# Folding a feed-forward's butterfly stages into its weights: at the start, or spread over token mixing, attention and GpSimd's later steps

## The chip, the core and the metric

The kernel runs on one core of one Trainium2 chip. The core has five engines with instruction queues of their own: TensorE (matrix products, transposes), VectorE, ScalarE, GpSimd (all three for work by element) and SyncE, which here only issues transfers. They work on SBUF, TensorE writes to PSUM (eight banks of 128 x 512 float32), and semaphores order them. The metric is the device time in microseconds of one execution, as a median over runs.

## The reference

A block in three parts on 16 images with 256 tokens of 256 features, and 32 text tokens for each. All is float32.

```
# 1. token mixing, per image: x is (64, 256, 4)
q, k, v = (einsum(x, W) + b for W, b in ...)          # 4 groups of 64 features
ek  = exp(k)
y   = sigmoid(q) * (exp(w_bias * mask) @ (ek * v)) / (exp(w_bias * mask) @ ek)
h   = layernorm(y @ out_w + out_b + x) * ln_g + ln_b
h   = concat(h, txt)                                  # 288 tokens per image
# 2. causal attention, 16 heads of 16
h   = h + attention(layernorm(h)) @ Wo + bo
# 3. feed-forward through two butterflies
u   = layernorm(h) @ W_exp + b_exp                    # 256 -> 1024
u   = gelu(butterfly(u, up_weights) + up_bias)        # 10 stages
y   = butterfly(u, down_weights) @ W_con + b_con + down_bias
h   = h + y
```

A stage of `butterfly` pairs each feature i with i + 2^stage and gives both new values as sums of the two old ones, weighted by coefficients of their own.

## The kernel before, in words

`build` makes four phases, and `run_phases` writes the instructions of each engine phase after phase: `prepare`, `mix_tokens`, `attend`, `feed_forward`. Nothing but semaphores ties the engines, so a phase of one engine may run while another engine is still in the phase before.

**Preparing.** Both butterflies are linear, so they are folded into `W_exp` (with its bias: 257 columns) and `W_con`, and the feed-forward itself is two products. A folded matrix has 1024 rows, as 8 blocks of 128 partitions. Of the 10 stages 7 stay within a block: `multiply_paths` makes from a table of coefficients the 128 x 128 matrix of each block (six elementwise products over a table of 2032 columns, each twice as wide as the one before), and TensorE multiplies with it (`through_block`, 8 products). The other 3 stages combine whole blocks: for each of the 8 blocks ScalarE makes `cross`, the partner block times a coefficient of its partition (L307), and VectorE adds the own block times its coefficient (`scalar_tensor_tensor`, L372). Such a pair is called a unit here: 2 matrices x 3 stages x 8 blocks = 48 units, ordered by the semaphores `crossed` and `folded`; `cross` has 4 slots, so that ScalarE is at most four units ahead. The stages' order is dn 0, dn 1, up 0, dn 2, up 1, up 2. Behind them TensorE multiplies the down matrix by its blocks and transposes the up matrix (L409), and both are split in a high part, rounded to the reduced float32 that TensorE takes (`fp32r`), and a low part with the rest, `w_dn` and `w_up`. Every product of two such numbers is three matmuls (`split_product`, L109 to L111: high*high, high*low, low*high). GpSimd splits the other weights in the same way (`split`, L441 the high part, L443 the low), `w_out` ahead of `x_lo` of batch 0, and the four attention weights behind it.

**Mixing.** 16 batches (images) in steps; in step s each engine takes batch s - lag for each part of its work, given by `turn.batch(lag)`. So batch 0 passes TensorE in steps 1 (k, v), 2 (q, numerator and denominator) and 4 (output product). In one step TensorE does the output product of batch s-4 (waits for `y_hi` and `y_lo`), q of s-2, k and v of s-1 (starts with L692), numerator and denominator of s-2. ScalarE: `x_hi`, `ek`, `eq`, `y_hi` (L597). VectorE: `den`, `rec`, `y` of s-3, the residual and its moments of s-4, `ekv` of s-1 (L657). GpSimd: three elementwise operations for the residual and the layernorm, `x_lo` (L535), `y_lo` (L759), moments. Mixing's ScalarE, TensorE and the first `x` loads stand behind the whole of `prepare` in their queues: TensorE asks that `dn_lo` has reached 2. Text tokens are normalised in ScalarE's step 10 (`TXT_AT`), which needs GpSimd's `rn_txt`.

**Attention.** 16 batches again, with lags up to 4. Per step TensorE transposes the normed tokens (`turn_xn`, L977), projects q and k, makes scores twice (once for the row maxima, once for the exponentials) and weighs the values, woven by a list `ORDER` of 30 places, in which m0 to m11 are the scores for the maxima. VectorE takes the maxima (L1142) and at the end of the step `split_maxima` writes them as three bf16 parts (L1171 to L1182); behind that comes `xt_lo` (L885) of the next batch, on which the projections wait. GpSimd adds a bias row to the residual (L1420; for batch 0 also twice to the text, L1416) at a step's start and makes 16 causal selects (L1449), one for each head, behind ScalarE's exponentials.

**Feed-forward.** 9 steps of 512 tokens: product, gelu, product; it reads `w_up`, `w_dn` and `b_gelu`.

## Time and profile before

| | us |
|---|---|
| median of 3 runs | 818.54 (816.07 to 818.59) |
| profiled execution | 814.33 |
| its span, first to last instruction | 812.6 |
| TensorE busy in matmuls | 719.6 (89%) |
| VectorE busy | 610.0 (75%) |
| ScalarE busy | 408.4 (50%) |
| GpSimd busy | 373.2 (46%) |
| mean granted clock of TensorE | 0.969 of full |

Times are counted from the span's first instruction. An engine is busy while an instruction of it runs; waits are not counted. The granted clock is the share of its full rate (2.4 GHz) at which TensorE was let run. The shares are means over four phases that differ: which engine sets the pace has to be read phase by phase.

### The profile page before, as it was taken

The page shows a single profiled execution, that of the slowest core. Times are in us where ns is not written, and L with a number is a line of the kernel's source. Part 1 is how long each engine was busy: PE and PEld are TensorE (multiplying, and loading weights), DVE is VectorE, ACT ScalarE, POOL GpSimd, SP SyncE. Part 2 cuts the span into 40 slices and gives each one's busy share as a digit, 9 for nine tenths or more (in the row PEclk, how much of TensorE's full clock was granted, in tenths as well). Part 3 has the DMA queues.
Part 4 walks back from the last instruction along what each step waited for, and adds up shares of the span by engine and source line. Part 5 has one row for each costly group of instructions (what it writes and reads, how often), then busy time and mean ns, then how long its engine had stood idle before and what let it go on. Part 6 is the DMA issues. An engine that isn't in the chain of part 4 may idle for free.

```text
span 812.6 us, 18072 instructions
## 1 busy us (share of the span) xinstructions
PE 719.6 (89%) x6488; PEld 589.9 (73%) x6488; DVE 610.0 (75%) x2020; ACT 408.4 (50%) x809; POOL 373.2 (46%) x647
## 2 busy tenths in 40 slices
PE   2379999986899999999999999987899999999994
PEld 2268888876666667777767677764698889888884
DVE  7948989987799888888889888884456665656652
ACT  4723444343366776666666776655433333333321
POOL 3356999986165554444545554434322221022200
PEclk9789999997899999999999999999999999999998
DMA  7412222103533333332223333300000000000000
GB/s 250 149 52 65 67 66 65 41 25 90 147 84 87 95 97 97 91 89 69 80 71 88 96 97 97 91 15 3 1 1 27 27 27 27 27 1 27 27 27 26
DMA packets 49426, 53.02 MB, mean 65 GB/s; under 512 B 6049, under 2 KB 46905, under 8 KB 49337
## 3 DMA queue, kind: packets, MB, share of 16 engines
q1 hardware_dynamic: 49337, 51.87, 21.8%
q8 instruction: 51, 0.84, 0.4%
q14 instruction: 38, 0.31, 0.1%
HBM read 17.78 MB, written 5.24 MB: 28 GB/s over the span
## 4 chain that ended last, share of the span: by engine, by line
PE 57%; DVE 18%; POOL 9%; DMA 6%; issue 4%; ACT 4%; SPq 1%; DVEq 0%; POOLq 0%; ACTq 0%
PE psum L109 13%; PE psum L111 12%; PE psum L110 12%; PE psum L705 6%; DMA v_rep<-v_txt_dram 5%; POOL prob L1449 4%; DVE psum L1142 4%; PE psum L1242 3%; DVE ff_g_hi L1608 2%; POOL parts L965 2%; PE psum L1358 2%; DVE fold_dn L372 1%; ACT prob L1049 1%; DVE rec L614 1%; DVE nmax L1142 1%
## 5 line engine op out<-in xcount | busy, mean ns | idle before, releaser
L1449 POOL TENSOR_SCALAR_AFFINE_SELECT prob<-prob 128x256 f32<-128x256 f32 x256 | 98.6, 408 | 56.7 <-ACT prob L1049 55.3
L1049 ACT ACTIVATE prob<-psum 128x448 f32<-128x448 f32 x256 | 119.2, 547 | 8.1 <-PE psum L1348 7.6
L1582 ACT ACTIVATE ff_g<-psum,b_gelu 128x512 f32<-128x512 f32 x72 | 49.7, 690 | 130.4 <-PE psum L111 129.2
L1142 DVE CUSTOM_DVE_ANT_0 psum<-psum,mask_m 128x256 f32<-128x256 f32 x256 | 102.7, 464 | 3.1 <-PE psum L1313 3.1
L1608 DVE TENSOR_SCALAR ff_g_hi<-ff_g 128x512 fp32r<-128x512 f32 x72 | 44.4, 617 | 79.2 <-ACT ff_g L1582 79.2
L109 PE MATMUL psum<-w_dn_hi,ff_g_hi 128*128 128x256 f32 x288 | 81.5, 283 | 8.4 <-DVE ff_g_lo L1610 8.4
L965 POOL TENSOR_TENSOR parts<-rest,parts 128x576 bf16<-128x576 f32 x30 | 38.5, 1284 | 108.3 <-ACT parts L961 108.3
L110 PE MATMUL psum<-w_dn_lo,ff_g_hi 128*128 128x256 f32 x288 | 80.4, 279 | 0.0
L111 PE MATMUL psum<-w_dn_hi,ff_g_lo 128*128 128x256 f32 x288 | 80.2, 279 | 0.0
L1142 DVE DVE_READ_ACCUMULATOR2_ANT nmax<- 128x1 f32 x512 | 72.7, 142 | 0.0
L1548 POOL TENSOR_SCALAR ff_ve<-ff_mv 128x4 f32<-128x4 f32 x9 | 2.5, 280 | 151.8 <-DVE ff_mv L1514 151.7
L1142 DVE CUSTOM_DVE_ANT_0 psum<-psum,mask_q 128x128 f32<-128x128 f32 x256 | 67.8, 327 | 5.5 <-PE psum L1303 5.5
L109 PEld LDWEIGHTS psum<-w_dn_hi,ff_g_hi 128*128 128x128 f32 x288 | 54.2, 188 | 15.1 <-DVE ff_g_lo L1610 12.3
L1348 PE MATMUL psum<-q_st,k_st 99*128 99x288 bf16 x256 | 63.3, 288 | 0.0
L109 PE MATMUL psum<-ff_xt_hi,w_up_hi 128*128 128x512 f32 x144 | 57.5, 399 | 0.0
L1347 PE MATMUL psum<-q_st,k_st 99*128 99x160 bf16 x256 | 56.5, 238 | 0.8 <-ACT prob L1049 0.6
L111 PE MATMUL psum<-ff_xt_hi,w_up_lo 128*128 128x512 f32 x144 | 57.0, 396 | 0.0
L110 PE MATMUL psum<-ff_xt_lo,w_up_hi 128*128 128x512 f32 x144 | 56.9, 395 | 0.0
L110 PEld LDWEIGHTS psum<-w_dn_lo,ff_g_hi 128*128 128x128 f32 x288 | 54.1, 188 | 2.9
L111 PEld LDWEIGHTS psum<-w_dn_hi,ff_g_lo 128*128 128x128 f32 x288 | 54.1, 188 | 0.0
L614 DVE RECIPROCAL rec<-den 128x512 f32<-128x512 f32 x16 | 53.6, 3353 | 0.6
L1358 PE MATMUL psum<-prob,v_aug 128*32 128x288 f32 x512 | 44.3, 418 | 10.4 <-POOL prob L1449 10.1
(227 smaller groups left out, 2143.8 us busy)
## 6 DMA issues: line engine op xcount, KB each, us to landing
q_st<-parts SPq DMA_DIRECT2D x96, 144.0 KB, 2.6
k_st<-parts SPq DMA_DIRECT2D x96, 144.0 KB, 2.6
x_raw<-in_x SPq DMA_DIRECT2D x16, 256.0 KB, 2.6
xt_raw<-in_xt SPq DMA_DIRECT2D x16, 256.0 KB, 2.7
out_h<-ff_out SPq DMA_DIRECT2D x16, 256.0 KB, 2.5
v_rep<-v_txt_dram SPq DMA_DIRECT2D x16, 128.0 KB
fold_up<-in_w_exp SPq DMA_DIRECT2D x1, 1028.0 KB, 10.1
fold_dn<-in_w_con SPq DMA_DIRECT2D x1, 1024.0 KB, 5.6
```

Source lines behind the costliest of these rows:

```text
L109: pe.matmul(out, a[0], b[0], start=start, stop=False, skip_group_check=check)
L110: pe.matmul(out, a[0], b[1], start=False, stop=False, skip_group_check=check)
L111: return pe.matmul(out, a[1], b[0], start=False, stop=stop, skip_group_check=check)
L614: dve.reciprocal(rec[:], den[:]).then_inc(s["rec_ready"], 1)
L965: eng.tensor_tensor(parts[:, 2, x], rest[:, x].rearrange("p a q -> p (a q)"), parts[:, 1, x], ALU.subtract).then_inc(s["parts_ready"], 1)
L1049: act.activation(prob[:, i % HSLOTS], k.psum[:, SCORE_BANKS[i % 3], 0:W_KT1 + S], ACT.Exp).then_inc(s["exp_done"], 1)
L1142: return dve.tensor_tensor_reduce(scores, scores, mask, -1.0, KEEP, ALU.add, ALU.min, out)
L1347: pe.matmul(out[:, 0:W_KT1], kk[rows, h, P:L], q[rows, h, P:S], start=True, stop=True)
L1348: pe.matmul(out[:, W_KT1:W_KT1 + S], kk[rows, h, 0:P], q[rows, h, 0:S], start=True, stop=True).then_inc(s["st_ps"], 1)
L1358: pe.matmul(k.psum[LT * j:LT * j + LT, 6, 0:S], v[:, 0, head[h]], prob[:, h % HSLOTS, W_KT1:], start=True, stop=False)
L1449: pool.affine_select(out=v, in_=v, compare_op=ALU.is_ge, fill=0.0, base=0, pattern=[[0, 2], [1, P]], channel_multiplier=-1).then_inc(s["se ...
L1608: dve.tensor_scalar(g_hi[:, c % 2], g[:, c % 2], 1.0, None, ALU.mult).then_inc(s["g_hi"], 1)
```

## The change

The order of the stages becomes up 0, dn 0, dn 1, dn 2, up 1, up 2. Only the units 0 to 13 stay ahead of mixing; units 14 to 21 go into mixing's step 1, 22 to 29 into step 2, and two into each of the steps 3 to 11, as the tuple `UNITS` says, for ScalarE between `eq` and `y_hi` (`cross_units`) and for VectorE behind `ekv` (`fold_units`). The last up stage is written to a tile of its own, `fold_up_last`. The path products of the down table are done by GpSimd in step 1 behind `x_lo`. The splits of `w_out` and of the attention weights, the small rows and the text moments move from GpSimd's preparation into its mixing steps 2 to 5 and 9, ahead of `y_lo`; the text statistics of VectorE move to step 8, `b_gelu` to step 13.

The block products of the down matrix and the transposes of the up matrix become eight pieces of one PSUM bank each. TensorE makes them in attention's second step (places m3 to m10 of `ORDER`), ScalarE copies each whole to SBUF (`leave_piece`), and GpSimd splits two of them behind its selects in each of four later steps (`split_piece`). The bias product that was at m8 goes to m11, and VectorE adds it behind `split_maxima`.

The loads are ordered anew: x of batch 0, the coefficients, the up table and `W_exp` first, then `W_con`; the seven small loads (two for the mixing weights instead of six, four of biases, one of the q bias) go to ScalarE's queue. Mixing's matmuls wait for units 0 to 7 and not for the folded weights; the output product of batch 0 waits for the split of `w_out`, the first product with `ew` for `ew_ready`, and the feed-forward for the pieces.

```diff
+            k.fold_up_last = sb("fold_up_last", [P, 8, UP_COLS], F32, early)
...
-    for x, i in (("dn", 0), ("dn", 1), ("up", 0), ("dn", 2), ("up", 1), ("up", 2)):
+    for x, i in (("up", 0), ("dn", 0), ("dn", 1), ("dn", 2), ("up", 1), ("up", 2)):
...
+    def fold_units(dve, units):
+        for u in units:
+            (x, i, s), n, f = steps[u // 8], u // 8, u % 8
+            dve.wait_ge(crossed, 8 * n + (f | 1 if (x, i) == ("up", 0) else f) + 1)
+            if i:
+                dve.wait_ge(folded, 8 * order[x, i - 1] + f + 1)
+            elif x == "up":
+                dve.wait_ge(block_ps["up"], f + 1)
+            if (x, i) == ("up", LAST) and f == 0:
+                dve.wait_ge(block_ps["up"], 8)
+            dve.scalar_tensor_tensor(
+                out=unit(x, i + 1, f), in0=unit(x, i, f), scalar=coef[x][:, s - IN_BLOCK, f, 0:1],
+                in1=cross[:, f % N_CROSS, 0:cols[x]], op0=ALU.mult, op1=ALU.add).then_inc(folded, 1)
+    def bias_gelu(dve):
+        dve.wait_ge(small_in, 64)
+        dve.wait_ge(folded, 48)
+        dve.tensor_tensor(k.b_gelu[:], k.fold_up_last[:, :, D], up_bias[:], ALU.add).then_inc(k.b_gelu_ready, 1)
...
+    def weights_piece(pe, i):
+        bank = FOLD_BANKS[i % 2]
+        wait_since(pe, k.piece_out, i - 1)
+        if i < 4:
+            if i == 0:
+                pe.wait_ge(path_steps["dn"], IN_BLOCK - 1)
+                pe.wait_ge(folded, 48)
+                pe.wait_ge(k.b_gelu_ready, 1)
+            for j in range(2):
+                last = through_block(pe, "dn", 2 * i + j, k.psum[:, bank, D * j:D * j + D])
+        else:
+            a, h = PIECES[i - 4]
+            for j in range(4):
+                last = pe.transpose(k.psum[:, bank, P * j:P * j + P], k.fold_up_last[:, 4 * h + j, P * a:P * a + P], k.ident[:])
+        last.then_inc(k.piece_ps, 1)
+    def piece(x, i):
+        if i < 4:
+            return k.w_dn[x][:, 2 * i:2 * i + 2].rearrange("p f c -> p (f c)")
+        a, h = PIECES[i - 4]
+        return k.w_up[x][:, a, 4 * h:4 * h + 4].rearrange("p c q -> p (c q)")
+    def whole_piece(i):
+        if i < 4:
+            return k.fold_dn[1][:, 2 * i:2 * i + 2].rearrange("p f c -> p (f c)")
+        a, h = PIECES[i - 4]
+        return k.table["dn"][:, HID * a + 4 * P * h:HID * a + 4 * P * (h + 1)]
+    def leave_piece(act, i):
+        act.wait_ge(k.piece_ps, i + 1)
+        act.activation(whole_piece(i), k.psum[:, FOLD_BANKS[i % 2]], ACT.Copy).then_inc(k.piece_out, 1)
+    def split_piece(pool, i):
+        pool.wait_ge(k.piece_out, 8)
+        pool.tensor_scalar(piece(0, i), whole_piece(i), 1.0, 0.0, ALU.mult, ALU.add).then_inc(piece_hi, 1)
+        pool.wait_ge(piece_hi, i + 1)
+        pool.tensor_tensor(piece(1, i), whole_piece(i), piece(0, i).bitcast(F32), ALU.subtract).then_inc(k.piece_lo, 1)
...
+    FOLD_BANKS = (4, 5)
+    PIECES = ((1, 1), (1, 0), (0, 1), (0, 0))
...
+        k.load_x(sp, Batch(0))
+        for x in ("up", "dn"):
             sp.dma_start(coef[x][:], io[f"coef_{x}"]).then_inc(coef_in, 16)
+        sp.dma_start(table["up"], io["table_up"]).then_inc(table_in["up"], 16)
+        sp.dma_start(fold["up"][0][:], io["w_exp"].rearrange("(f p) c -> p f c", p=P)).then_inc(fold_in["up"], 16)
         sp.dma_start(fold["dn"][0][:], io["w_con"].rearrange("(f p) c -> p f c", p=P)).then_inc(fold_in["dn"], 16)
         sp.dma_start(raw_ew[:], io["ew"].rearrange("(t p) q -> p t q", p=P)).then_inc(ew_in, 16)
         sp.dma_start(raw_mask[:], io["mask"].rearrange("(t p) q -> p t q", p=P)).then_inc(ew_in, 16)
+        k.load_x(sp, Batch(1))
+        sp.dma_start(table["dn"], io["table_dn"]).then_inc(table_in["dn"], 16)
+        sp.dma_start(raw_out[:], io["w_out"].rearrange("(a p) n -> p a n", p=P)).then_inc(out_in, 16)
+        sp.dma_start(k.rows[:], io["rows"].partition_broadcast(P)).then_inc(small_in, 16)
         sp.dma_start(raw_bqk[:], io["b_qk"]).then_inc(small_in, 16)
         sp.dma_start(up_bias[:], io["up_bias"]).then_inc(small_in, 16)
         sp.dma_start(k.b_v[:], io["b_v"]).then_inc(small_in, 16)
         for w in range(4):
             sp.dma_start(raw_att[:, w], io["w_att"][w].rearrange("(a p) n -> p a n", p=P)).then_inc(att_in, 16)
+        sp.dma_start(txt, io["txt"].rearrange("(t p) d -> p t d", p=P)).then_inc(txt_in, 16)
     def scalar(act):
...
+        k.mix_first["x_hi"](act)
...
+        cross_units(act, range(EARLY_UNITS))
         act.wait_ge(ew_masked, 1)
...
+        fold_units(dve, range(8))
+        dve.wait_ge(ew_in, 32)
+        dve.tensor_tensor(masked_ew[:], raw_ew[:], raw_mask[:].bitcast(U8), ALU.mult).then_inc(ew_masked, 1)
+        fold_units(dve, range(8, EARLY_UNITS))
...
+        def split_out():
+            pool.wait_ge(out_in, 16)
+            split(k.w_out[0][:], k.w_out[1][:], raw_out[:], 3)
+        def split_att(w):
+            pool.wait_ge(att_in, 64)
+            if w == 0:
+                pool.tensor_scalar(raw_att[:, 0], raw_att[:, 0], HD ** -0.5, 0.0, ALU.mult, ALU.add).then_inc(q_scaled, 1)
+                pool.wait_ge(q_scaled, 1)
             split(k.w_att[0][:, w], k.w_att[1][:, w], raw_att[:, w], 4 + w)
+        def small_rows():
+            pool.wait_ge(small_in, 64)
+            pool.tensor_scalar(k.b_qk[:, 0], raw_bqk[:, 0], HD ** -0.5, 0.0, ALU.mult, ALU.add)
...
+    k.paths_dn = lambda pool: multiply_paths(pool, "dn")
...
+EARLY_UNITS = 14
+UNITS = {1: (14, 22), 2: (22, 30)} | {3 + i: (30 + 2 * i, 32 + 2 * i) for i in range(9)}
+FOLDED_AT = 13
...
+            k.cross_units(act, units_of(turn))
...
+            k.fold_units(dve, units_of(turn))
+            if turn.is_step(TXT_AT - 2):
+                k.text_stats(dve)
+            if turn.is_step(FOLDED_AT):
+                k.bias_gelu(dve)
...
-        pe.wait_ge(k.split_lo, 3)
+        pe.wait_ge(k.split_lo, 2)
         pe.wait_ge(k.zeroed, 3)
-        pe.wait_ge(k.dn_lo, 2)
+        pe.wait_ge(k.folded, 8)
+        pe.wait_ge(k.crossed, 8)
...
+            if turn.is_step(1):
+                k.paths_dn(pool)
+            if turn.is_step(2):
+                k.split_out()
+                k.split_att(0)
+            if turn.is_step(3):
+                k.split_att(1)
+                k.small_rows()
+            if turn.at in (4, 5):
+                k.split_att(turn.at - 2)
+            if turn.is_step(TXT_AT - 1):
+                k.text_moments()
...
+                for i in range(2):
+                    k.leave_piece(act, i)
                 act.wait_ge(s["v_txt_ps"], 1)
                 act.activation(v_txt.rearrange("p t d -> p (t d)"), k.psum[:, 6:8].rearrange("p b c -> p (b c)"),
                                ACT.Copy).then_inc(s["v_txt_out"], 1)
+                for i in range(2, 8):
+                    k.leave_piece(act, i)
...
-                if starts(max_b) and g == 3:
-                    dve.wait_ge(s["b_ps"], 1)
-                    dve.tensor_tensor(k.rows[:, ATT_BO], k.rows[:, ATT_BO], k.psum[:, 5, 0:D], ALU.add).then_inc(s["b_out"], 1)
...
+            if starts(max_b):
+                dve.wait_ge(s["b_ps"], 1)
+                dve.tensor_tensor(k.rows[:, ATT_BO], k.rows[:, ATT_BO], k.psum[:, 5, 0:D], ALU.add).then_inc(s["b_out"], 1)
...
+                    if starts(max_b) and i in PIECE_AT:
+                        k.weights_piece(pe, PIECE_AT.index(i))
...
+                if 4 <= b.n < 8:
+                    for i in range(2):
+                        k.split_piece(pool, 2 * (b.n - 4) + i)
...
+PIECE_AT = (3, 4, 5, 6, 7, 8, 9, 10)
...
+                pe.wait_ge(k.piece_lo, 8)
+                pe.wait_ge(k.b_gelu_ready, 1)
```

`cross_units` holds the loop over units that ScalarE had, `multiply_paths` takes the engine as an argument, and `text_stats`, `small_rows` and `text_moments` hold the same instructions as before.

## Rows read from the trace of the kernel before

**Rows 1.** TensorE's timeline; columns: start us, us busy, what, [idle before <-who ended it].

```profile
49.97 0.77 PE L692 MATMUL psum<-b_kv,ones 128*128 128x512 f32 x1 [3.93 <-POOL x_lo L535]
...
65.27 0.36 PE L109 MATMUL psum<-w_out_hi,y_hi 128*128 128x256 f32 x1 [1.04 <-POOL y_lo L759]
...
135.19 0.36 PE L109 MATMUL psum<-w_out_hi,y_hi 128*128 128x256 f32 x1
```

**Rows 2.** Stretch by stretch: busy us of each engine, granted clock, DMA share, GB/s.

```profile
80.50:158.60 78.10, 77.05 (x480) 68.84 (x481) 69.76 (x93) 35.68 (x64) 74.89 (x91) 1.00 0.22 64
```

**Rows 3.** GpSimd's timeline, two turns of mixing's steady part.

```profile
102.58 1.27 POOL L759 TENSOR_TENSOR y_lo<-y,y_hi 128x512 fp32r<-128x512 f32 x1
...
110.39 1.28 POOL L759 TENSOR_TENSOR y_lo<-y,y_hi 128x512 fp32r<-128x512 f32 x1
```

**Rows 4.** The other engines' timelines in the same turn.

```profile
103.96 0.36 PE L109 MATMUL psum<-w_out_hi,y_hi 128*128 128x256 f32 x1
...
109.31 0.63 ACT L597 ACTIVATE y_hi<-y 128x512 fp32r<-128x512 f32 x1
...
108.06 0.69 DVE L617 TENSOR_TENSOR y<-psum,rec 128x512 f32<-128x512 f32 x1
...
110.34 0.66 DVE L657 TENSOR_TENSOR ekv<-psum,ek 128x512 f32<-128x512 f32 x1
```

**Rows 5.** The page's DMA issues (KB, us to landing), and the first block product.

```profile
fold_up<-in_w_exp SPq DMA_DIRECT2D x1, 1028.0 KB, 10.1
...
14.43 5.55 PE L391 MATMUL psum<-fold_up,table_up 128*128 128x257 f32 x16 [14.43 <-DVE table_up L338]
...
19.20 2.84 ACT L307 ACTIVATE cross<-psum,coef_up 128x257 f32<-128x257 f32 x7 [0.93 <-PE psum L391]
...
19.82 3.24 DVE L372 SCALAR_TENSOR_TENSOR fold_up<-psum,coef_up,cross 128x257 f32<-128x257 f32 x8
```

**Rows 6.** A fold of VectorE beside a subtraction of GpSimd, from the timelines.

```profile
24.33 1.48 DVE L372 SCALAR_TENSOR_TENSOR fold_dn<-fold_dn,coef_dn,cross 128x256 f32<-128x256 f32 x1
...
24.22 1.31 POOL L443 TENSOR_TENSOR w_out_lo<-raw_out,w_out_hi 128x512 fp32r<-128x512 f32 x1
```

**Rows 7.** GpSimd's timeline behind the preparation.

```profile
36.32 0.34 POOL L459 TENSOR_SCALAR txt_ve<-txt_mv 128x4 f32<-128x4 f32 x1 [0.68 <-DVE txt_mv L364]
...
38.60 0.43 POOL L467 TENSOR_SCALAR b_qk<-raw_bqk 128x2 f32<-128x2 f32 x1
...
40.81 0.63 POOL L441 TENSOR_SCALAR w_att_hi<-raw_att 128x512 fp32r<-128x512 f32 x1
...
41.52 1.27 POOL L443 TENSOR_TENSOR w_att_lo<-raw_att,w_att_hi 128x512 fp32r<-128x512 f32 x1
```

**Rows 8.** The stretch behind TensorE's gap of 3.93, as in rows 2.

```profile
50.00:56.00 6.00, 6.00 (x21) 5.34 (x22) 0.69 (x1) 1.18 (x2) 1.10 (x1) 0.53 0.62 178
```

**Rows 9.** TensorE's timeline, transposes behind two gaps.

```profile
39.43 1.97 PE L409 MATMUL psum<-ident,fold_up 128*128 128x128 f32 x16 [2.47 <-DVE fold_up L372]
...
212.72 1.09 PE L977 MATMUL psum<-ident,xn 128*128 128x128 f32 x4 [2.47 <-DVE nmax L1142]
```

**Rows 10.** GpSimd and VectorE at a boundary of attention steps.

```profile
371.97 1.28 POOL L1420 TENSOR_TENSOR h_all<-h_all,rows 128x512 f32<-128x512 f32 x1
...
372.70 0.58 DVE L1171 TENSOR_TENSOR nmax<-nmax_txt,own_head 128x16 f32<-128x16 f32 x1
...
374.03 0.21 DVE L1182 TENSOR_TENSOR mparts<-nmax_rest,mparts 128x48 bf16<-128x48 f32 x1
...
374.47 0.69 DVE L885 TENSOR_TENSOR xt_lo<-psum,xt_hi 128x512 fp32r<-128x512 f32 x1 [0.23 <-ACT xt_hi L879]
```

**Rows 11.** The same at the boundary near 235.

```profile
234.12 2.51 POOL L1416 TENSOR_TENSOR h_all<-h_all,rows 128x512 f32<-128x512 f32 x2
...
235.47 0.20 DVE L1176 CAST mparts<-nmax 128x48 bf16<-128x48 f32 x1
235.71 0.99 DVE L1178 TENSOR_TENSOR nmax_rest<-nmax,mparts 128x48 f32<-128x48 f32 x1
```

More of the change, by code:

```diff
@@ L256, in unit, with cross_units @@
     def unit(x, i, f):
-        return k.psum[:, f, 0:UP_COLS] if x == "up" and i == 0 else fold[x][i % 2][:, f, :]
+        if x == "up" and i in (0, LAST + 1):
+            return k.psum[:, f, 0:UP_COLS] if i == 0 else k.fold_up_last[:, f, :]
+        return fold[x][i % 2][:, f, :]
+    def cross_units(act, units):
+        for u in units:
+            (x, i, s), n, f = steps[u // 8], u // 8, u % 8
+            bit = 1 << (s - IN_BLOCK)
+            if x == "dn" and i == 0 and f == 0:
+                act.wait_ge(fold_in[x], 16)
+            if i:
+                act.wait_ge(folded, 8 * order[x, i - 1] + (f ^ bit) + 1)
+            elif x == "up":
+                act.wait_ge(block_ps["up"], (f ^ bit) + 1)
+            wait_since(act, folded, u + 1 - N_CROSS)
+            act.activation(cross[:, f % N_CROSS, 0:cols[x]], unit(x, i, f ^ bit), ACT.Copy,
+                           scale=coef[x][:, s - IN_BLOCK, f, 1:2]).then_inc(crossed, 1)
@@ new lines, in through_block @@
+    def through_block(pe, x, f, out):
+        at, n = stage_columns(IN_BLOCK - 1 if x == "up" else 0, x == "dn")
+        return pe.matmul(out, table[x][:, at + n * f:at + n * (f + 1)], fold[x][0 if x == "up" else (LAST + 1) % 2][:, f, :],
+                         start=True, stop=True)
+    def weights_piece(pe, i):
[13 more added lines that the diff above has]
+        last.then_inc(k.piece_ps, 1)
@@ L263, in sync @@
         sp.dma_start(fold["dn"][0][:], io["w_con"].rearrange("(f p) c -> p f c", p=P)).then_inc(fold_in["dn"], 16)
-        sp.dma_start(table["up"][:], io["table_up"]).then_inc(table_in["up"], 16)
-        sp.dma_start(fold["up"][0][:], io["w_exp"].rearrange("(f p) c -> p f c", p=P)).then_inc(fold_in["up"], 16)
-        sp.wait_ge(k.zeroed, 2)
-        for j in range(2):
-            for w in range(3):
-                sp.dma_start(raw_tok[C * j:C * j + C, w, C * j:C * j + C], io["w_tok"][w]).then_inc(tok_in, 16)
@@ L291, in scalar @@
+        act.dma_start(raw_bq[:], io["b_tok_q"]).then_inc(tok_in, 16)
         act.wait_ge(k.zeroed, 3)
         act.activation(warm[:], k.half_neg[:, 0:1], ACT.Exp)
+        k.mix_first["x_hi"](act)
         act.wait_ge(coef_in, 32)
[L294 to L308 removed]
@@ L347, in vector @@
         k.attend_masks(dve)
+        multiply_paths(dve, "up")
         dve.wait_ge(coef_in, 32)
-        for n, (x, i, s) in enumerate(steps):
-            if n == 1:
-                multiply_paths("up")
-            if n == 3:
-                dve.wait_ge(ew_in, 32)
-                dve.tensor_tensor(masked_ew[:], raw_ew[:], raw_mask[:].bitcast(U8), ALU.mult).then_inc(ew_masked, 1)
-            if n == 4:
-                multiply_paths("dn")
-            if n == 5:
-                dve.wait_ge(txt_in, 16)
-                for t in range(4):
-                    dve.bn_stats(txt_stats[:, t], txt[:, t]).then_inc(stats_txt, 1)
-                dve.wait_ge(stats_txt, 4)
-                for t in range(4):
-                    dve.bn_aggr(txt_mv[:, t], txt_stats[:, t]).then_inc(stats_txt, 1)
-            for f in range(8):
-                dve.wait_ge(crossed, 8 * n + (f | 1 if (x, i) == ("up", 0) else f) + 1)
-                if i:
-                    dve.wait_ge(folded, 8 * order[x, i - 1] + f + 1)
-                elif x == "up":
-                    dve.wait_ge(block_ps["up"], f + 1)
-                dve.scalar_tensor_tensor(
-                    out=fold[x][(i + 1) % 2][:, f, :], in0=unit(x, i, f), scalar=coef[x][:, s - IN_BLOCK, f, 0:1],
-                    in1=cross[:, f % N_CROSS, 0:cols[x]], op0=ALU.mult, op1=ALU.add).then_inc(folded, 1)
@@ L387, in tensor @@
-    def tensor(pe):
-        def through_block(x, f):
-            at, n = stage_columns(IN_BLOCK - 1 if x == "up" else 0, x == "dn")
-            out = k.psum[:, f, 0:UP_COLS] if x == "up" else k.psum[:, f // 2, D * (f % 2):D * (f % 2) + D]
-            pe.matmul(out, table[x][:, at + n * f:at + n * (f + 1)], fold[x][0 if x == "up" else (LAST + 1) % 2][:, f, :],
-                      start=True, stop=True).then_inc(block_ps[x], 1)
+        fold_units(dve, range(8))
+        dve.wait_ge(ew_in, 32)
@@ L554, in sync, with units_of @@
         run_steps(step, BATCH, 3)
+    def units_of(turn):
+        return range(*UNITS[turn.at]) if turn.at in UNITS else ()
     def scalar(act):
-        act.wait_ge(k.split_lo, 3)
+        act.wait_ge(k.nb_done, 1)
         def step(turn):
```

149 lines of the change are left out of this document (61 added, 88 removed).

## The prediction

> **What bounds the kernel now.** I read the page's totals first: TensorE is busy nearly everywhere but at the front, so an edit pays where TensorE waits. TensorE's own timeline shows the place: its second product of mixing waits 3.93 for GpSimd and starts at 49.97, the first product of the mixing output starts at 65.27, the same nine turns later at 135.19 [rows 1]. Then I split the span into stages: from 80.5 to 158.6 all is steady, TensorE busy 77.05 of 78.10 at full clock, but GpSimd 74.89 as well [rows 2]. The timeline of one step shows who leads: `y_lo` starts at 102.58 and at 110.39, a period of 7.81, GpSimd has no idle between, and TensorE starts the output product 0.1 after `y_lo` ends (103.85, 103.96) [rows 3, 4]. The reader is to see an engine at 96% leading one at 99%: in mixing GpSimd is the bound and TensorE follows it. Two neighbours are close behind: ScalarE's `y_hi` ends at 109.94, 0.45 before GpSimd takes it; VectorE ends `ekv` at 111.00, 7.05 after the step's start, 0.75 before the next [rows 4]. Work put on any of the three costs once it passes these margins.
>
> **The gain at the front.** After: x, the coefficients, `table_up` and `w_exp` are loaded first. `w_exp`, the third megabyte in the queue, landed 10.1 after its issue, near 13 [rows 5]; with three quarters of a megabyte less ahead of it, about 11. VectorE's path products (ready at 14.43 before, behind eight folds of 0.40) lose those 3.2 and end at 11.2; 0.5 more for x, which now goes ahead of the table in the queue: 11.7. TensorE's eight block products take 5.55 [rows 5]: 17.3. ScalarE's crosses (7 in 2.84, 0.41 each) and VectorE's folds (8 in 3.24, 0.40 each) follow the blocks [rows 5]: eight folded at about 19. The seven small loads move to ScalarE's queue, where they run ahead of any cross; hidden. Mixing's first matmul: about 19.2.
>
> **The fill, steps 1 to 3.** What holds it is a collision. A fold reads two tiles of SBUF, and beside a GpSimd operation it waits: one took 1.48 instead of the 0.40 of [rows 5] while `w_out_lo` ran from 24.22 to 25.53 [rows 6]. So wherever GpSimd is busy the folds go one per GpSimd operation. Units 14 to 29 (steps 1, 2) meet: x_lo of batch 1 (22.0 to 23.3); the down paths, six products now on GpSimd, not in this trace: by the 1.28 of 512 elements and 0.43 at most for the smallest [rows 3, 7], 2016 elements are 5.0, and 5.5 with what each op costs by itself, with fold turns 7.2 (bounds 4 and 9); x_lo; the splits, 0.71 + 1.27 each, from start to start and to the end [rows 7]; one more like a hi part for the scaling. Unit 25 is done near 37.6. Only then can ScalarE cross unit 29 (four slots) and, behind it, round x of batch 3 (38.6); GpSimd stands meanwhile and units 26 to 29 pass at 0.40. den of batch 0 starts at about 39.7; y was ready at 108.75, 4.8 after its step's start [rows 4], so here at 44.5, y_hi 45.2, y_lo 46.5, and the first output product starts at about 46.9. That is 18.4 before 65.27. If folds never waited, GpSimd's own sum decides: 41.5. If ScalarE's stall did not free them: 49.2.
>
> **Steps 4 to 12**, until the tenth output product. Before: 135.19 - 65.27 = 69.9 [rows 1].
> - ScalarE crosses two units between eq and y_hi in steps 3 to 11: y_hi starts 0.82 later, 0.45 of it is margin on paper, but the ring out product, kv, ek, eq, crosses, y_hi, y_lo closes in 8.26 instead of 7.82. GpSimd, held up to 0.4 by two folds, needs 8.2. I take 8.3 in steps 6, 7, 8, 10, 11: 41.5. VectorE: 7.05 + 0.8 + waits for `y_lo` is just under it.
> - Step 4: TensorE has stood over 6 us before the out product. After the gap of 3.93 ahead of 49.97 its granted clock was 0.53 in the mean up to 56 [rows 8], that is 5.7 us at 1.2 GHz and not 2.4, which do 2.85 of work. 8.26 + 2.85 = 11.1.
> - Step 5: GpSimd's 7.82 + 1.98 (last attention split) + 0.3 for folds = 10.1.
> - Step 9: text moments, 36.32 to 38.60, 2.28 [rows 7], ahead of y_lo: 8.2 + 2.3 = 10.5. VectorE's text statistics in step 8 hide behind it; `b_gelu` in step 13 fits in its 0.75.
> - Step 12: 7.8.
> Sum 11.1 + 10.1 + 41.5 + 10.5 + 7.8 = 81.0, 11.1 more than before. Steps 5 and 9 leave TensorE gaps of 2.4 and 2.8; a gap of 2.47 left it at full clock once and dropped it once (four transposes in 1.09 after 212.72 against sixteen in 1.97) [rows 9]. One of the two: 2.85.
>
> **Attention.** Step 2: eight pieces add 5.5 to 7.5 of TensorE (eight block products, 5.55 at most, and sixteen transposes, 1.97) and eight ScalarE copies of 0.6 [rows 4, 5, 9]. TensorE had 2.47 idle at this step's end [rows 9]. It is over by some 3, but without that gap the next projections need not run at half clock, which gives about 2.5 back: cost 0.5 (bounds 2 gained, 3 lost). The splits of the pieces on GpSimd, two of 1.98 per step in steps 7 to 10, come behind its last select, where it has little else to do, and look free. They are not: there VectorE splits the maxima, with three two-input operations. Today the first waits out GpSimd's residual add (0.58 for 16 columns) and the last ends at 374.24 [rows 10]. With three adds queued at the first such place, the second and third waited too (0.99) [rows 11]. With hi, lo, hi, lo and the add queued, `L1171` comes at 372.70 and the first lo at 371.97 + 0.71 = 372.68, a tie [rows 7, 10]. Won, the chain ends 0.9 later; lost, 2.1 later. xt_lo, and TensorE's projections on it, are behind it on VectorE with 0.2 to spare (374.47) [rows 10]. Mean 1.3, four times: 5.2 (bounds 2.0 and 7.6). The cast between them is one input: it took 0.20 with an add in flight [rows 11], so I charge nothing for it. The Trainium skill (SBUF — State Buffer, Who interferes with whom) says the pair of ports shared by VectorE and GpSimd is an exclusive lock, and that a cast, too, can take it in a two-port mode; by that, both casts would wait, each place would cost about 3.7, and the sum would be 9.6 worse. The 0.20 row speaks against it for this shape.
>
> Feed-forward: its waits on pieces are long met; nothing.
>
> **Sum against the profiled execution** (span 812.6, time 814.33; the median of the runs is 818.54, 4.2 above, and all differences are carried to it). 18.4 - 11.1 - 2.85 - 0.5 - 5.2 = -1.25: slower by 1.25. Median 819.8.
>
> **Forecast (0.42): the early start is paid back.** 816 to 823.5. The gain stands at the first output product and is gone by attention's step 11.
>
> **Rival, faster (0.31): the fill is not throttled.** If the down paths cost 4, or folds find more openings, the first output product comes 3 to 5 earlier; TensorE's gap before it then shrinks and the 2.85 of step 4, or that of a later gap, goes too. 819.8 - 4 - 5.7 = 810.1. For it: folds without GpSimd beside them ran at 0.40; against: the 1.48 of [rows 6].
>
> **Rival, slower (0.24): the clock falls at the new gaps.** The four attention gaps (1 to 2 us in front of the projections) and both in mixing. Each fall costs 2.85. I count one of six; from two on, slower than before; three more give 828.4. For it: 212.72; against: after 39.43 no fall [rows 9].
>
> **Other cases (0.03):** the casts wait as well, 829; or mixing waits for the small loads on ScalarE's queue. The Trainium skill (DMA: Bandwidth & Descriptors, Issuing engines are not separate DMA queues) says that loads of several engines interleave on the same sixteen; if the seven stood behind all 3 MB of bulk, the splits would start at about 15 instead of 10 and mixing at 20.3 instead of 19.2, 1.1 worse. No row of before has a load of ScalarE.
>
> **How the numbers follow.** 0.3% of 818.5 is 2.5 us, what a measurement here can tell from no change. Below 816.1: the faster rival and a little of the last, 0.32. Within: 0.26 of the forecast. Above 821.0: the rest of the forecast (0.16), the slower rival, 0.02: 0.42. Range 808 to 829: the bounds of fill (5.4 better, 2.3 worse), boundaries (3.2, 2.4) and step 2 (2.5, 2.5) together with the falls; beyond each end lies about 0.09. The forecast's own range is 816 to 823.5.
>
> **What the profile after should show.** First L692 near 19; first out product near 47, with TensorE at half clock behind it; `y_lo` every 8.3 in steps 6 to 8, 10 and 11, later 7.8; a step of about 10 with the last attention split and one with the text moments; folds of 0.7 to 1.5 in steps 1 and 2; in attention the maxima's subtractions taking up to 1.3 at four boundaries, no loss at later ones. What would make it wrong: the out product before 43, a mixing period that stays at 7.8, or pieces that GpSimd ends before VectorE asks.

## The result, and the profile after

The changed kernel takes 810.68 (median of 4 runs, 808.81 to 811.82), the kernel before on the same chip 818.40 (4 runs, 816.07 to 818.59): ratio 0.991, 95% interval 0.9883 to 0.9937. Faster by 0.9%, where I forecast 819.8 and slower. Two later comparisons of the same pair gave 0.9917 (0.9898 to 0.9935) and 0.9909 (0.9888 to 0.9929). In this first comparison the kernel before took 4 more than in the four later groups (medians 813.93 to 814.78), so the gain is put at 7.7 here and at 6.0 to 6.5 there.

The fill came out almost as forecast. Timelines of TensorE, VectorE and GpSimd (start, us, what), against [rows 1, 6]; after's L752 is before's L692, L289 is L372, L833 is L759:

```profile
19.15 0.47 PE L752 MATMUL psum<-b_kv,ones 128*128 128x512 f32 x1 [2.00 <-DVE fold_up L289]
...
46.69 0.55 PE L109 MATMUL psum<-w_out_hi,y_hi 128*128 128x256 f32 x1 [7.96 <-POOL y_lo L833]
...
23.23 5.89 POOL L418 TENSOR_TENSOR table_dn<-table_dn 128x32 f32<-128x32 f32 x6
45.17 1.37 POOL L833 TENSOR_TENSOR y_lo<-y,y_hi 128x512 fp32r<-128x512 f32 x1 [4.56 <-ACT y_hi L649]
...
23.05 7.76 DVE L289 SCALAR_TENSOR_TENSOR fold_dn<-fold_dn,coef_dn,cross 128x256 f32<-128x256 f32 x8
...
31.33 8.38 DVE L289 SCALAR_TENSOR_TENSOR fold_dn<-fold_dn,coef_dn,cross 128x256 f32<-128x256 f32 x8
39.64 0.68 DVE L662 SCALAR_TENSOR_TENSOR den<-eq,psum 128x512 f32<-128x512 f32 x1
```

Mixing starts at 19.15 (forecast 19.2), `den` of batch 0 (the first divisor of mixing) at 39.64 (39.7), the first output product at 46.69 (46.9). Eight folds take 7.76 and 8.38 beside a busy GpSimd, not 3.2. In the two other profiles of the changed kernel (a2, g1) mixing starts at 19.91 and 20.02, `den` at 40.12 and 38.77, the output product at 47.17 and 45.81.

Steps 4 to 12, by stretches (columns as in [rows 2]) and by GpSimd's `y_lo`:

```profile
45.00:57.00 12.00, 10.31 (x48) 9.54 (x48) 9.64 (x14) 3.21 (x7) 6.63 (x6) 0.67 0.14 44
57.00:66.00 9.00, 7.86 (x49) 6.88 (x48) 8.60 (x11) 4.14 (x8) 8.60 (x11) 1.00 0.17 46
...
75.00:100.00 25.00, 22.86 (x144) 20.46 (x143) 23.53 (x39) 12.50 (x24) 23.09 (x29) 1.00 0.22 64
100.00:110.00 10.00, 7.97 (x43) 7.25 (x43) 8.07 (x12) 5.30 (x11) 8.69 (x11) 0.83 0.19 52
```

```profile
102.66 0.36 PE L109 MATMUL psum<-w_out_hi,y_hi 128*128 128x256 f32 x1 [2.03 <-issue]
...
82.91 1.52 POOL L833 TENSOR_TENSOR y_lo<-y,y_hi 128x512 fp32r<-128x512 f32 x1 [0.38 <-ACT y_hi L649]
...
91.38 1.44 POOL L833 TENSOR_TENSOR y_lo<-y,y_hi 128x512 fp32r<-128x512 f32 x1 [0.37 <-ACT y_hi L649]
...
101.30 1.27 POOL L833 TENSOR_TENSOR y_lo<-y,y_hi 128x512 fp32r<-128x512 f32 x1
...
111.06 1.27 POOL L833 TENSOR_TENSOR y_lo<-y,y_hi 128x512 fp32r<-128x512 f32 x1 [1.94 <-ACT y_hi L649]
```

`y_lo` now waits for ScalarE (0.38), as it did not before [rows 3]; the period is 8.47. (A step is counted here from one `y_lo` to the next.) Step 9, with the text moments, takes 9.92, and step 10, behind TensorE's gap of 2.03, 9.76: there the granted clock is 0.83.

In attention, TensorE's four transposes of the third batch start at 208.06 (212.72 in [rows 9]) and the next at 228.60 (235.30 before): TensorE's gap ahead of them is gone, and the step that follows is 2.0 shorter.

```profile
208.06 0.60 PE L1051 MATMUL psum<-ident,xn 128*128 128x128 f32 x4
...
228.60 0.66 PE L1051 MATMUL psum<-ident,xn 128*128 128x128 f32 x4
```

A boundary of attention steps with two pieces, GpSimd's timeline and VectorE's, against [rows 10]:

```profile
365.87 0.62 POOL L352 TENSOR_SCALAR w_up_hi<-table_dn 128x512 fp32r<-128x512 f32 x1
366.57 1.27 POOL L354 TENSOR_TENSOR w_up_lo<-table_dn,w_up_hi 128x512 fp32r<-128x512 f32 x1
367.81 0.62 POOL L352 TENSOR_SCALAR w_up_hi<-table_dn 128x512 fp32r<-128x512 f32 x1
...
366.30 0.21 DVE L1249 TENSOR_TENSOR nmax<-nmax_txt,own_head 128x16 f32<-128x16 f32 x1
366.54 0.20 DVE L1254 CAST mparts<-nmax 128x48 bf16<-128x48 f32 x1
366.78 1.12 DVE L1256 TENSOR_TENSOR nmax_rest<-nmax,mparts 128x48 f32<-128x48 f32 x1
367.94 0.20 DVE L1258 CAST mparts<-nmax_rest 128x48 bf16<-128x48 f32 x1
368.18 0.30 DVE L1260 TENSOR_TENSOR mparts<-nmax_rest,mparts 128x48 bf16<-128x48 f32 x1
```

One of VectorE's three two-input operations waits long (1.12 for 0.21), for the end of the subtraction. The first and the last start while a rounding copy is nearly done, end just behind it (366.51 behind 366.49, 368.48 behind 368.43), and so take only 0.21 and 0.30. The chain from the first to the end of the last takes 2.18; at the boundary of [rows 10] it took 1.54.

**The account by stages.** I profiled each kernel three times (the executions above and the runs a1, a3, a2, g1 below). Means, and what I had forecast:

| stage | before | after | difference | forecast |
|---|---|---|---|---|
| start to first `y_lo` | 63.10 | 45.04 | -18.1 | -18.4 |
| to the tenth `y_lo` | 69.97 | 81.41 | +11.4 | +11.1 +2.85 |
| six more `y_lo` | 50.01 | 49.99 | 0 | 0 |
| to attention's third transposes | 28.67 | 31.35 | +2.7 | +3 |
| to the fourth | 22.59 | 20.54 | -2.05 | -2.5 |
| to the sixteenth | 275.86 | 276.79 | +0.9 | +5.2 |
| to the end | 302.18 | 303.48 | +1.3 | 0 |
| span | 812.37 | 808.60 | -3.8 | +1.25 |

### The profile page after: what moved, and what is told of

Same layout as the page of the kernel before. It is cut to its first block, busy times and chain, and to the rows that moved or that the text cites. A ratio compares the mean times of both kernels' runs of the same rounds, so it can differ in the third digit from the quotient of the medians.

```text
span 810.1 us, 18094 instructions
## 1 busy us (share of the span) xinstructions
PE 717.6 (89%) x6488; PEld 588.1 (73%) x6488; DVE 616.9 (76%) x2011; ACT 409.0 (50%) x814; POOL 394.1 (49%) x669
## 4 chain that ended last, share of the span: by engine, by line
PE 59%; DVE 15%; POOL 7%; DMA 7%; issue 5%; ACT 4%; SPq 1%; DVEq 0%; POOLq 0%; ACTq 0%
PE psum L109 13%; PE psum L111 12%; PE psum L110 12%; DMA v_rep<-v_txt_dram 6%; PE psum L767 5%; POOL prob L1531 4%; PE psum L1320 3%; DVE psum L1220 3%; DVE ff_g_hi L1694 2%; POOL parts L1039 2%; PE psum L1438 2%; DVE fold_dn L289 1%; DVE rec L666 1%; DMA fold_up<-in_w_exp 1%; ACT prob L1123 1%
## 6 DMA issues: line engine op xcount, KB each, us to landing
fold_dn<-in_w_con SPq DMA_DIRECT2D x1, 1024.0 KB, 11.4
```

## The experiments

All ratios are to the kernel before on the same chip, medians in us. The groups of runs were taken on different chips (e1 to e3 on one, a2 and c1 to c6 on another), so kernels of different groups are compared by their ratios.

| run | edit | median | ratio, 95% interval |
|---|---|---|---|
| a1_before_again | none, before | 815.21 | 1.0003 (0.9986 to 1.0020) |
| a3_before_third | none, before | 814.69 | 1.0009 (0.9991 to 1.0026) |
| a2_after_again | none, after | 808.44 | 0.9917 (0.9898 to 0.9935) |
| g1_after_third | none, after | 808.28 | 0.9909 (0.9888 to 0.9929) |
| c1_pieces_twice | double piece work | 808.64 | 0.9921 (0.9904 to 0.9938) |
| c2_paths_late | paths in step 19 | 811.23 | 0.9955 (0.9937 to 0.9974) |
| c3_cross_behind | crosses behind `y_hi` | 807.89 | 0.9916 (0.9897 to 0.9935) |
| c4_att_step3 | one split later | 807.51 | 0.9905 (0.9888 to 0.9923) |
| c5_text_17 | text moments later | 809.05 | 0.9916 (0.9887 to 0.9944) |
| c6_units_first | no spreading | 809.52 | 0.9946 (0.9926 to 0.9966) |
| e1_splits_early | c3, splits in steps 3, 4 | 803.95 | 0.9878 (0.9859 to 0.9897) |
| e2_units_even | c3, two units a step | 803.30 | 0.9882 (0.9833 to 0.9930) |
| e3_both | e1 and e2 | 802.94 | 0.9866 (0.9844 to 0.9889) |

**The two kernels again.** 

> The kernel before, unchanged, once more, for the clock and span of each of its executions. The two profiled executions differ by 2.5 (spans 812.6 and 810.1), the two medians by 7.7. Theory A: the profiled execution of before was a lucky one; its other executions have one or two more falls of TensorE's clock, each worth about 2.9, that the changed kernel does not have. Then most spans here are 814.5 to 817 with a mean clock of 0.95 to 0.965, and a span near 812.6 comes with a clock near 0.969. Rival B: the clock is the same in all executions (0.969 within 0.002) and the executions differ by something else, transfers for example, that the change makes shorter.

> The changed kernel, unchanged, once more. Theory A: spans of 807 to 811 at clocks of 0.971 to 0.979, span and clock in line (about 2.9 for each 0.0035 of clock); a ratio to before of 0.990 to 0.992. Rival B: spans spread at one clock. The wait of GpSimd for the transfer of the text values (v_rep) is about 0.2 longer per attention step than in the profile of before if the change causes it (theory), or is as often shorter if it is chance (rival).

> The kernel before once more, for a third profile of it: how much of the difference between two profiles is the execution's. Stages up to the last y_lo should agree within 0.3 with the two profiles at hand (120.0 from first to last); the rest moves by 1 to 2 with the falls of the clock.

> The changed kernel once more, for a third profile. The stages of the three profiles of before and the two of after add up to 3.7 faster, the timed spans to 6.5. If that gap is chance among profiled executions, the third profile's span is 805 to 807 and the stage behind attention's last full step takes 302 to 303 (before: 302.2 in the mean of three, after: 304.2 and 303.0). If profiled executions of this kernel are slower than timed ones as a rule, it is 808 or more again.

The spans of 71 executions of the kernel before lie between 809.2 and 816.8, mean 812.9 at a mean granted clock of 0.9703; 14 of the changed kernel between 805.1 and 810.1, mean 807.2 at 0.9745. So theory A has the sign: the changed kernel is less often at the lower clock. Its numbers did not come: of a1's twelve spans three lie above 814.5, and the 71 clocks at 0.965 to 0.975. Nor is the clock all: at 0.969 alone the spans run from 811.6 to 816.8, as rival B had it.

Taken as (1 - clock) x span, 24.2 are lost to the lower clock before and 20.6 after: 3.6 of the 5.7 between the means, at most, since a low clock costs nothing while TensorE waits. The profiles show where it lies, by the same measure: in the stage up to the first `y_lo` 9.0 before and 3.6 after, in steps 4 to 12 0 and 4.9, between the third and the fourth transposes 3.2 and 0, behind the sixteenth transposes 7.0 and 8.1. So this time is part of the stages above and not a gain that comes on top of them.

The third profile of after was 808.3, with 303.25 behind the sixteenth transposes: the second case that I had written down. The three profiled executions of after (808.6 in the mean) lie 1.8 above its eleven others, those of before (812.4) do not lie above theirs (812.9). So the stages explain 3.8 of a gain of 5.7, and where the other 1.9 belong stays open, since timed executions have no trace. GpSimd's waits for the text values add up to 18.3, 18.8 and 20.8 in the profiles of before and to 22.3, 18.7 and 19.0 in those of after: no difference beyond their scatter.

**What a boundary costs.** 

> The changed kernel with each piece's splitting made twice as long: GpSimd makes one more rounding copy and one more two-input subtraction of the same 512 columns, in halves, into a scratch tile, so 4 more us in each of attention's steps 7 to 10. The kernel computes the same. If a boundary costs what GpSimd's two-input operations hold back of VectorE's split of the maxima, as I forecast (1.3 for each boundary with the pieces as they are), twice as many such operations cost as much again or more, up to 5 in all, and the boundary's chain of five operations takes 3 instead of 2.1. Rival, after the trace of the change: a piece's work lies almost wholly where nobody waits, the boundary costs 0.3, and doubling it costs under 2.5 (the additional work delays the residual add and the next selects, if anything).

```
...
 pool.wait_ge(piece_hi, i + 1)
+for c in range(2):
+    half = piece(0, i)[:, D * c:D * c + D].bitcast(F32)
+    pool.tensor_scalar(k.again[:], half, 1.0, 0.0, ALU.mult, ALU.add).then_inc(piece_again, 1)
+    pool.wait_ge(piece_again, 4 * i + 2 * c + 1)
+    pool.tensor_tensor(k.again[:], half, k.again[:], ALU.subtract).then_inc(piece_again, 1)
+    pool.wait_ge(piece_again, 4 * i + 2 * c + 2)
 pool.tensor_tensor(piece(1, i), whole_piece(i), piece(0, i).bitcast(F32), ALU.subtract).then_inc(k.piece_lo, 1)
...
```

808.64 against 808.44: 0.2, the rival's side. The stage from the fourth to the sixteenth transposes takes 276.67 (276.79 with the pieces as they are). The boundary's chain took 1.4 to 1.9 here, shorter than with single pieces, since copies and short subtractions alternate; VectorE's and GpSimd's timelines:

```profile
365.83 0.20 DVE L1265 CAST mparts<-nmax_rest 128x48 bf16<-128x48 f32 x1
366.07 0.50 DVE L1267 TENSOR_TENSOR mparts<-nmax_rest,mparts 128x48 bf16<-128x48 f32 x1
...
365.78 0.73 POOL L358 TENSOR_TENSOR again<-w_up_hi,again 128x256 f32<-128x256 f32 x1
```

In the twelve piece boundaries of the three profiles of after the chain takes 2.35 in the mean, 1.76 in the same boundaries of before: 0.6 each. Two of the twelve are lost ties as I had described them (3.14 and 3.09); one, from a2:

```profile
342.53 1.17 DVE L1249 TENSOR_TENSOR nmax<-nmax_txt,own_head 128x16 f32<-128x16 f32 x1
...
343.98 0.34 DVE L1256 TENSOR_TENSOR nmax_rest<-nmax,mparts 128x48 f32<-128x48 f32 x1
...
344.59 1.08 DVE L1260 TENSOR_TENSOR mparts<-nmax_rest,mparts 128x48 bf16<-128x48 f32 x1
```

What a longer chain costs is read from TensorE, which uses its result `mparts`. TensorE's timeline at the boundary of [rows 10] in before, at 366 in after, and at this lost tie in a2:

```profile
373.75 1.53 PE L1242 MATMUL psum<-ident,ctx_u 128*128 128x128 f32 x12
375.21 0.29 PE L1232 MATMUL psum<-ident_bf,mparts 128*48 128x128 bf16 x2
```

```profile
367.64 1.53 PE L1320 MATMUL psum<-ident,ctx_u 128*128 128x128 f32 x12
369.10 0.29 PE L1310 MATMUL psum<-ident_bf,mparts 128*48 128x128 bf16 x2
```

```profile
345.73 0.29 PE L1310 MATMUL psum<-ident_bf,mparts 128*48 128x128 bf16 x2 [0.72 <-DVE mparts L1260]
...
346.33 0.40 PE L109 MATMUL psum<-xt_hi,w_att_hi 128*128 128x288 f32 x1 [0.29 <-DVE xt_lo L959]
```

Ahead of `mparts` and of the projections TensorE has twelve transposes of `ctx_u`, 1.53. In before the chain ends at 374.24, 0.97 ahead of its use. In the ten won ties of after it ends 0.61 to 0.63 ahead, and TensorE waits for nothing. In each of the two lost ones TensorE waits 0.72 for `mparts` and 0.29 for `xt_lo`: 1.0. With the work in halves the chain ends 1.25 ahead at all four boundaries, so c1 loses no tie and its TensorE waits for neither. c1 is thus no test of twice the wait. By these waits the pieces cost 1.0 in 2 boundaries of 12, 0.7 for an execution's four.

**What throttles the fill.** 

> The changed kernel with the path products of the down table moved from GpSimd's mixing step 1 to its step 19, ahead of the last moments. Theory of the fill (folds go one per GpSimd operation while it is busy): 5.9 of GpSimd's work leaves steps 1 and 2, eight folds of step 1 take 0.40 each and not 0.97, and the first output product starts 4 to 6 earlier, at 41 to 43; TensorE's gap ahead of it shrinks from 8.0 to 3 or 4. Moved work costs up to 2 in step 19. Net 3 to 5 faster than the changed kernel, about 806. Rival: the fill is bound by the ring of ScalarE, VectorE and TensorE and not by GpSimd; then the first output product moves by under 1 and the kernel is no faster, or up to 3 slower by step 19.

```
...
-            if turn.is_step(1):
-                k.paths_dn(pool)
...
+            if turn.is_step(BATCH + 3):
+                k.paths_dn(pool)
             if b := turn.batch(4):
                 moments1(b)
```

> The changed kernel with the first attention weight's scaling and split moved from GpSimd's mixing step 2 to its step 3, where GpSimd stood for 4.6 ahead of the first y_lo. If the eight folds of step 2 are held by GpSimd's two-input operations, as the profiles show (8.4 to 8.6 for eight, one per GpSimd operation), three fewer operations beside them let them end 2 to 4 earlier: the first y_lo at 42 to 43.5 and not 45.4, TensorE's gap ahead of the first output product shorter by as much; 2 to 4 faster in all. Rival: the moved work makes GpSimd itself the last in step 3 (2.8 more there, 4.6 free), or the folds just meet x_lo instead; then under 1.

```
                 k.split_out()
+            if turn.is_step(3):
                 k.split_att(0)
-            if turn.is_step(3):
                 k.split_att(1)
...
```

VectorE's folds of steps 1 and 2, first in c2, then in c4:

```profile
25.44 3.25 DVE L289 SCALAR_TENSOR_TENSOR fold_dn<-fold_dn,coef_dn,cross 128x256 f32<-128x256 f32 x8
...
30.00 8.64 DVE L289 SCALAR_TENSOR_TENSOR fold_dn<-fold_dn,coef_dn,cross 128x256 f32<-128x256 f32 x8 [0.28 <-ACT cross L275]
```

```profile
24.62 9.13 DVE L289 SCALAR_TENSOR_TENSOR fold_dn<-fold_dn,coef_dn,cross 128x256 f32<-128x256 f32 x8
...
34.28 3.25 DVE L289 SCALAR_TENSOR_TENSOR fold_dn<-fold_dn,coef_dn,cross 128x256 f32<-128x256 f32 x8
```

The same eight folds take 3.25 where GpSimd has nothing to do and 8.6 to 9.1 where it is busy; the unedited kernel has 8.38 in step 2 of one profile and, where GpSimd stood idle for part of them, 4.63 in g1's. That settles the collision. The gain did not come in either run. In c2 the folds that became free were not the ones that `den` waits for, and the first `y_lo` came at 44.09 (45.04 in the mean of after). From mixing's start to the first output product it took 24.9, where the three profiles of after took 25.8 to 27.5, but mixing itself started later (20.68), in part because `W_exp` landed at 12.43 and not at 11.6 to 11.9. Behind the paths in step 19 TensorE waited 3.6 at 193.55. The kernel is 2.8 slower than the changed one: my own numbers missed, and the outcome is the rival's (no gain, up to 3 lost in step 19), though not by its mechanism, since step 2's folds were still held by GpSimd. In c4 `den` came at 37.44, 1.3 to 2.7 earlier than in the three profiles of after, but GpSimd had the moved work left and no idle ahead of `y_lo`, at 44.71: the rival. Its 0.9 over a2 is within the intervals.

**The steps with two units.** 

> The changed kernel with ScalarE's two crosses of a step behind y_hi and not between eq and y_hi. My working held that the crosses make the ring out product, kv, ek, eq, crosses, y_hi, y_lo close in 8.26. If that is the bound, the steps 6 to 8, 10 and 11 fall from 8.2 to 8.3 to about 7.8 to 7.9: 2 to 3 faster than the changed kernel. Rival: the bound of these steps is VectorE (7.05 of its own, two folds and their waits for GpSimd); then the period stays at 8.2 or grows, since the folds now wait for later crosses, and the time is the same or 1 to 2 slower.

```
-            k.cross_units(act, units_of(turn))
...
                 act.activation(y_hi[:], y[:], ACT.Copy).then_inc(s["y_hi_ready"], 1)
+            k.cross_units(act, units_of(turn))
```

GpSimd's timeline in c3:

```profile
82.06 1.28 POOL L833 TENSOR_TENSOR y_lo<-y,y_hi 128x512 fp32r<-128x512 f32 x1
...
90.05 1.27 POOL L833 TENSOR_TENSOR y_lo<-y,y_hi 128x512 fp32r<-128x512 f32 x1
```

7.99 against 8.22 to 8.25 in a2, and no wait for ScalarE. The ring was the bound by 0.25, not by 0.45, and the gain is 1.35 in place of 2 to 3; then GpSimd, held by folds, is next at 7.99. The last `y_lo` is 1.35 earlier (174.87, 176.22); the median alone (0.6) would not have shown it.

> The changed kernel with the text tokens' statistics, moments and normalising moved from mixing's steps 8, 9, 10 to steps 15, 16, 17. Step 9 takes 9.8 to 9.9 with the moments ahead of y_lo and would take 8.2 without: 1.6 earlier there. In step 16 GpSimd has no x_lo (1.28), so the moments' 2.3 cost 1.0 there or less: net 0.5 to 1.6 faster than the changed kernel. Rival: TensorE waits in step 17 for the normalised text, and the boundary to attention moves later by 1 to 2: net 0 to 1 slower.

The edit is `TXT_AT = 17` for 10. Step 9 takes 8.22 and not 9.9, as expected, but step 16 takes 8.68 (7.44 in a2), and attention's third transposes come at 207.16 (207.66 in a2). Most of it is moved and not saved (the last `y_lo` is 0.75 earlier, 175.47 for 176.22). The time, 809.05, is the rival's, but its mechanism did not occur: TensorE has no wait for the normalised text.

**What the spreading is worth.** 

> The changed kernel with all 48 units folded ahead of mixing (EARLY_UNITS 48, no units in mixing's steps); load order, GpSimd's closures, pieces and their splits as changed. It tells what the spreading alone is worth. 34 units more at 0.41 put mixing's start at about 33.5 and not 19; the fill has no folds then and takes about 20, as before (43.2 to 63.9), so the first y_lo comes at 53 to 54, 8 later than in the changed kernel; but steps 6 to 12 take 7.8 and not 8.2 to 8.3 (9.3 less over steps 4 to 12 with the two long ones remaining). Theory C: the spread gives its gain of the front back almost wholly; the last y_lo comes within 2 of the changed kernel's 176.2, and the time is within 2 of its 808.4. Rival D: the spread is what wins; then this kernel is near the kernel before, 812 to 814.

```
-EARLY_UNITS = 14
-UNITS = {1: (14, 22), 2: (22, 30)} | {3 + i: (30 + 2 * i, 32 + 2 * i) for i in range(9)}
+EARLY_UNITS = 48
+UNITS = {}
```

First and last `y_lo` of c6, then of a2:

```profile
52.52 1.26 POOL L833 TENSOR_TENSOR y_lo<-y,y_hi 128x512 fp32r<-128x512 f32 x1
...
176.66 1.27 POOL L833 TENSOR_TENSOR y_lo<-y,y_hi 128x512 fp32r<-128x512 f32 x1 [1.36 <-ACT y_hi L649]
```

```profile
45.65 1.37 POOL L833 TENSOR_TENSOR y_lo<-y,y_hi 128x512 fp32r<-128x512 f32 x1 [3.33 <-ACT y_hi L649]
...
176.22 1.26 POOL L833 TENSOR_TENSOR y_lo<-y,y_hi 128x512 fp32r<-128x512 f32 x1 [2.13 <-ACT y_hi L649]
```

The changed kernel is 7 earlier at the front and 0.4 earlier at the end of mixing. Theory C: of the 6 that the change gains, the spreading as made is worth about 1 (809.52 against 808.44, with intervals that overlap); the rest is what left the front altogether: the block products, transposes, copies and splits of the folded weights, the other closures of GpSimd, and the loads' order. These were not tried apart.

**A better version.** 

> Crosses behind y_hi (as in the run before: period 7.99 and not 8.22), and the attention weights' splits 0, 1, 2 all in GpSimd's mixing step 3 and split 3 in step 4 instead of steps 2, 3, 4, 5. Step 5 then has no split: it should take 8.0 and not 9.9. The last y_lo, at 174.9 with the crosses alone, comes at 173 to 173.5; the time is 805.5 to 806.5. Rival: step 3 with 6.7 of splits makes GpSimd late for the first y_lo by as much as is saved; then the last y_lo stays at 174.5 to 175 and the time at 808.

```
             if turn.is_step(2):
                 k.split_out()
+            if turn.is_step(3):
                 k.split_att(0)
-            if turn.is_step(3):
                 k.split_att(1)
+                k.split_att(2)
                 k.small_rows()
-            if turn.at in (4, 5):
-                k.split_att(turn.at - 2)
+            if turn.is_step(4):
+                k.split_att(3)
...
```

> Crosses behind y_hi, and from step 2 on two units in each step (2 to 14) and not eight in step 2; attention's splits where the change has them. den of batch 0 waits today for step 2's eight folds (8.4 for eight beside GpSimd, until 39.6). With two, VectorE is free 6 earlier and the first y_lo can come at 40 to 42; three more steps carry units (0.2 each). Last y_lo 170 to 172, time 803 to 805. Rival: GpSimd's own work of steps 1 to 3 (paths 5.9, splits 9.5, three x_lo 4) is the bound of the fill and ends at 41; then the first y_lo comes at 43 or later and the net is under 2.

```
-UNITS = {1: (14, 22), 2: (22, 30)} | {3 + i: (30 + 2 * i, 32 + 2 * i) for i in range(9)}
-FOLDED_AT = 13
+UNITS = {1: (14, 22)} | {2 + i: (22 + 2 * i, 24 + 2 * i) for i in range(13)}
+FOLDED_AT = 16
```

> Both together. With VectorE out of the way in the fill, GpSimd is its bound, so the splits that went into step 3 delay the first y_lo by about what they save in step 5: the last y_lo as in e2 within 1, time 803 to 805. If the fill still has room on GpSimd, 1.5 less than e2.

e1 ends mixing at 171.80 and is faster than I expected (803.95): step 5 takes 8.04 and the first `y_lo` stays at 45.41, so step 3 had the room. First and last `y_lo` of e2, then of e3:

```profile
40.32 1.44 POOL L833 TENSOR_TENSOR y_lo<-y,y_hi 128x512 fp32r<-128x512 f32 x1
...
167.91 1.27 POOL L833 TENSOR_TENSOR y_lo<-y,y_hi 128x512 fp32r<-128x512 f32 x1 [1.38 <-ACT y_hi L648]
```

```profile
42.67 1.25 POOL L834 TENSOR_TENSOR y_lo<-y,y_hi 128x512 fp32r<-128x512 f32 x1
...
169.19 1.27 POOL L834 TENSOR_TENSOR y_lo<-y,y_hi 128x512 fp32r<-128x512 f32 x1 [1.36 <-ACT y_hi L648]
```

With two units in step 2 the first `y_lo` comes 5 earlier, and TensorE's gap ahead of the first output product is 2.94 and not 7.96. e2's last `y_lo` is 2 earlier than the earliest I expected. In e3 GpSimd has no idle ahead of the first `y_lo`: it is the fill's bound, as expected; the last `y_lo` is 1.3 behind e2's, where I had allowed 1. e2 (800.65 to 809.54) and e3 cannot be told apart. e3, at 802.94, beats the kernel before by 1.1% to 1.6%. The changed kernel did not run beside it; its ratios (0.9917, 0.9909, 0.991) lie above e3's interval, which ends at 0.9889, while their intervals begin at 0.9898, 0.9888 and 0.9883; e3 is most likely the faster.

## Why the prediction was wrong

**Right: the front and the fill.** Start of mixing, `den`, the first output product: within 0.4 in the first profile, within 1.1 in all three. The folds went one per GpSimd operation. In part terms made up for each other: the down paths with the folds beside them took 5.89, where the working had 7.2. The rival "the fill is not throttled" had the right time, 810.1, by luck: its mechanism did not occur, since the first output product was not 3 to 5 early.

**Steps 4 to 12: the terms held within 0.6, the extra fall of the clock was priced twice too high.** Step 4 took 11.1, 10.0 and 10.8 in the three profiles (forecast 11.1), step 5 9.8 to 9.9 (10.1), the steps of 8.3 took 8.2 to 8.5, step 9 9.9 (10.5). One of the two later gaps dropped the clock in each profile, as forecast, and the step behind it took 9.8 or 9.9 in place of 8.2 to 8.4: 1.5, not 2.85. I had charged TensorE's whole lost work, though TensorE stands 0.5 to 0.8 ahead of each output product in the ordinary steps, which other engines rule; that this slack takes up the difference fits, and was not tried apart. Together 2.5 too much: 1.35 for the fall, 0.6 for step 9, 0.5 for step 4, the rest small.

**Attention's steps 2 and 3: right.** 2.7 lost, 2.05 given back; 0.6 for the forecast 0.5.

**The step that failed: the boundaries with the pieces.** 5.2 was forecast, 0.9 came, less than what profiles of one kernel differ by in this stage (275.0 to 277.2 before), and c1 with twice the work costs 0.2. The wait was right in kind: VectorE's two-input operations waited for GpSimd's splits. Two sizes were wrong. The chain grew by 0.6 and not by 1.5 in the mean, since I measured from one boundary where it took 1.54 and not from the mean of 1.76, and counted a lost tie as often as a won one: a won tie costs 0.45 (forecast 0.9) and a lost one 1.35 (2.1), and a lost one comes in 2 of 12. More than that, I took TensorE to be 0.2 behind the chain. That 0.2 is `xt_lo`'s own wait for ScalarE; TensorE first has the twelve transposes of `ctx_u`, 1.53, and uses the chain's result 0.97 after its end. So a won tie costs TensorE nothing and a lost one 1.0: 0.7 in all for 5.2.

**The base.** I carried differences of profiles to the median of one group, 818.54, which was about 4 above what the kernel before took in every later group. The kernels' profiles differ by 3.8, their executions by 5.7, the medians of the first comparison by 7.7. My rival on the clock had the sign wrong: over the whole execution the change takes time at the lower clock away (24.2 to 20.6). The tail (+1.3, forecast 0) is about what profiles of one kernel differ by (301.6 to 303.0 before).

In numbers: 1.25 - 4.3 (boundaries) - 2.5 (steps 4 to 12) + 1.3 (tail) + 0.3 (front) + 0.1 = -3.8, from the unrounded stages.
